# A state-space layer on eight cores: GpSimd's multiply by C over four tiles at once, with its other work in front of it

**Trace summary.** The page is one execution under the profiler, slowest core; times in us unless marked ns, Lnnn a source line. Parts: engine busy times, 40 slices in busy tenths (PEclk is TensorE's granted clock), DMA queues, the critical chain, the costliest instruction groups (busy, mean ns, idle before and its releaser), DMA issues. The chain is left out here.

```text
span 937.5 us, 10518 instructions; the slowest of 8 cores (914.2 to 937.5 us)
## 1 busy us (share of the span) xinstructions
PE 818.4 (87%) x3436; PEld 463.0 (49%) x3436; DVE 710.6 (76%) x923; ACT 478.7 (51%) x775; POOL 598.2 (64%) x461
## 2 busy tenths in 40 slices
PE   3898879899988758888898969999899898899898
PEld 3543334343322213333444438888778786555455
DVE  6789889998999989998999963474674552744665
ACT  5667666576564455565777735243343121344353
POOL 3177879998998868887999945133333480255163
PEclk9799769799755558857999988888888999988799
DMA  7324462082163730701712029523332459354001
GB/s 227 88 65 112 108 164 76 31 202 90 65 127 91 194 106 3 166 4 48 143 45 80 0 60 277 169 68 124 112 113 68 126 159 266 78 100 127 2 2 45
DMA packets 69158, 96.79 MB, mean 103 GB/s; under 512 B 7024, under 2 KB 29808, under 8 KB 69104
## 3 DMA queue, kind: packets, MB, share of 16 engines
q1 hardware_dynamic: 69104, 96.13, 38.3%
HBM read 67.46 MB, written 24.90 MB: 99 GB/s over the span
## 5 line engine op out<-in xcount | busy, mean ns | idle before, releaser
L494 POOL TENSOR_TENSOR s_hc<-s_h,s_C_in 128x512 f32<-128x512 f32 x256 | 328.3, 1306 | 76.2 <-DVE s_h L864 70.5
L700 ACT ACTIVATE s_dt_ps<-s_dt_ps,s_negA 128x512 f32<-128x512 f32 x256 | 167.5, 660 | 119.2 <-PE s_dt_ps L1057 113.7
L1057 PE MATMUL s_dt_ps<-s_both_in,s_spread 64*128 64x512 f32 x252 | 152.4, 605 | 25.5 <-DVE s_h L864 25.4
L1076 PE MATMUL s_dtx_ps<-s_both_in,s_spread 64*128 64x512 f32 x252 | 136.9, 577 | 37.8 <-DVE s_dtxB L847 37.0
L864 DVE TENSOR_TENSOR_SCAN s_h<-s_dt_ps,s_carry,s_dtxB 128x512 f32<-128x512 f32 x128 | 160.9, 1269 | 7.3 <-issue 7.3
L847 DVE TENSOR_TENSOR s_dtxB<-s_dtx_ps,s_B_in 128x512 f32<-128x512 f32 x224 | 149.9, 669 | 21.3 <-PE s_dtx_ps L1076 14.0
L864 DVE TENSOR_TENSOR_SCAN s_h<-s_dt_ps,s_dtxB 128x512 f32<-128x512 f32 x128 | 155.0, 1211 | 7.6 <-DVE s_dtxB L847 4.0
L1076 PEld LDWEIGHTS s_dtx_ps<-s_both_in,s_spread 64*128 64x128 f32 x252 | 52.1, 224 | 128.9 <-DVE s_dtxB L847 85.6
L1464 POOL TENSOR_TENSOR s_w_tail<-s_raw,s_w_head 128x1536 fp32r<-128x1536 f32 x14 | 50.1, 3576 | 99.6 <-ACT s_w_head L1360 99.6
L1057 PEld LDWEIGHTS s_dt_ps<-s_both_in,s_spread 64*128 64x128 f32 x252 | 55.5, 220 | 85.0 <-DVE s_h L864 75.4
L1084 PE MATMUL s_y_ps<-s_hc,s_gather 128*32 128x512 f32 x512 | 90.3, 786 | 2.9 <-POOL s_hc L494 2.9
(11 more groups left out here) (367 smaller groups left out, 1576.5 us busy)
## 6 DMA issues: line engine op xcount, KB each, us to landing
both_s<-s_parts SPq DMA_DIRECT2D x28, 256.0 KB, 3.0
s_both_in<-both_s SPq DMA_DIRECT2D x28, 256.0 KB, 6.6
s_C_in<-C_s SPq DMA_DIRECT2D x28, 256.0 KB, 8.2
s_k_stack<-k_s SPq DMA_DIRECT2D x12, 512.0 KB, 7.9
k_s<-s_kq_out SPq DMA_DIRECT2D x8, 512.0 KB, 4.0
s_raw<-gate_w SPq DMA_DIRECT2D x14, 256.0 KB, 3.8
s_raw<-up_w SPq DMA_DIRECT2D x14, 256.0 KB, 4.6
s_raw<-down_w SPq DMA_DIRECT2D x14, 256.0 KB, 4.9
```

What stands on the lines that cost most here:

```text
L494: nc.gpsimd.tensor_tensor(hc[:, w % 8], h[:, w % 8], C_in[:, it % 2, v % 4], ALU.mult).then_inc(multiplied, 1)
L700: nc.scalar.activation(decay(w), decay(w), ACT.Exp, scale=negA[:, i:i + 1]).then_inc(exp_done, 1)
L1057: nc.tensor.matmul(decay(w), spread[0:64, q], both_in[0:64, u, r, :], start=True, stop=True).then_inc(dt_ready, 1)
L1076: nc.tensor.matmul(dtx_ps[:, n % 2], spread[64:P, q], both_in[64:P, u, r, :], start=True, stop=True).then_inc(dtx_ready, 1)
```

**Old kernel.**

| what | us |
|---|---|
| median of 3 runs | 952.26 (944.42 to 957.01) |
| span of the profiled execution, slowest core | 937.5 (cores 914.2 to 937.5) |
| busy: TensorE, VectorE | 818.4, 710.6 |
| busy: GpSimd, ScalarE | 598.2, 478.7 |
| GpSimd's multiply by C, first and last start | 40.3, 548.6 |

**Computes.**

```python
def _selective_scan(x, dt, A, B, C):
    ...
    def step(h, inp):
        x_t, dt_t, B_t, C_t = inp
        dA = jnp.exp(dt_t[..., None] * A)
        h = dA * h + (dt_t * x_t)[..., None] * B_t[:, :, None, :]
        y = jnp.einsum('bgpn,bgn->bgp', h, C_t)
        return (h, y)
...
dt = jax.nn.softplus(dt_raw @ dt_proj_w.T + dt_proj_b)
...
y = _selective_scan(x, dt, A, Bm, Cm).reshape(b, l, D_INNER)
y = y + x.reshape(b, l, D_INNER) * D_param
y = y * jax.nn.silu(z)
```

**Change tried.** GpSimd goes through spans of tiles, 63 of four tiles and then 2, 1 and 1. For each span it does first its own dtx*B (of the tile seven ahead of the span's first) and the softplus operations or weight subtractions of all tiles of the span, and then one multiply by C over the whole span. `multiplied` now counts spans, so the waits on it are converted with `mults`.

```diff
+    SPANS = [(w, GROUP) for w in range(0, TILES_ALL - GROUP, GROUP)] + [(TILES_ALL - GROUP, 2), (TILES_ALL - 2, 1), (TILES_ALL - 1, 1)]
+    mults = lambda w: next(n + 1 for n, (start, count) in enumerate(SPANS) if w < start + count)
...
-                        sp.wait_ge(multiplied, TILES * (it - 1))
+                        sp.wait_ge(multiplied, mults(TILES * (it - 1) - 1))
...
-                for w in range(UP * HALF_TILES):
-                    t, i = divmod(w, HALF_TILES)
-                    it, v = divmod(w, TILES)
+                def times_c(start, count):
+                    it, v = divmod(start, TILES)
                     if v == 0 and it:
                         pool.wait_ge(cx_loaded[it % 2], cx_load(it))
-                    if w < REP:
-                        pool.wait_ge(A_ready, C_HEAD + w + 1)
-                    if w % GROUP == 0 and w >= 8:
-
-                        pool.wait_ge(summed, w // GROUP - 1)
-                    if w + LEAD in POSITION and pooled(w + LEAD):
-                        spread_b(w + LEAD)
-                    pool.wait_ge(scanned, w + 1)
-                    nc.gpsimd.tensor_tensor(hc[:, w % 8], h[:, w % 8], C_in[:, it % 2, v % 4], ALU.mult).then_inc(multiplied, 1)
+                    if start == 0:
+                        pool.wait_ge(A_ready, C_HEAD + REP)
+                    if start % GROUP == 0 and start >= 8:
+
+                        pool.wait_ge(summed, start // GROUP - 1)
+                    pool.wait_ge(scanned, start + count)
+                    slots = slice(start % 8, start % 8 + count)
+                    nc.gpsimd.tensor_tensor(hc[:, slots], h[:, slots], C_in[:, it % 2, v % 4:v % 4 + count], ALU.mult).then_inc(multiplied, 1)
+
+                def beside(w):
+
+                    t, i = divmod(w, HALF_TILES)
                     if t == 0:
...
+                for start, count in SPANS:
+                    ahead = start + GROUP + LEAD
+                    if start % GROUP == 0 and ahead in POSITION and pooled(ahead):
+                        spread_b(ahead)
+                    for w in range(start, start + count):
+                        beside(w)
+                    times_c(start, count)
...
-                        dve.wait_ge(multiplied, w - 7)
+                        dve.wait_ge(multiplied, mults(w - 8))
...
-                    pe.wait_ge(multiplied, GROUP * (g + 1))
+                    pe.wait_ge(multiplied, mults(GROUP * (g + 1) - 1))
```

**Estimate beforehand.** The prediction took the scan stage to be bound by VectorE's work per tile, with GpSimd following through a ring of eight tiles. It summed 952 - 6 + 3 = 949 us, with a range of 936 to 962 us.

**Effect.** The edit cost 1.5% of the run time.

| | before | after |
|---|---|---|
| median of 4 runs each, us | 950.89 (944.42 to 957.01) | 959.86 (956.79 to 962.79) |
| ratio after / before | | 1.0152, 95% interval 1.0107 to 1.0197 |
| profiled execution, us: slowest core's span | 937.5 | 957.8 (the execution's time 959.65) |
| cores' spans | 914.2 to 937.5 | 930.6 to 957.8 |
| first to last scan, mean of 8 cores | 509.2 | 523.1 |

A forecast was written before the change was run, and what follows sets the result against it.

The forecast's parts named there:

- What bounds the stage: Scan stage, about 40 to 550 us: VectorE's work per tile (scan 1.21 or 1.27 us, dtx*B 0.67) sets the pace.
- GpSimd's saving: GpSimd's multiply by C: four tiles cost about 4.71 us instead of 5.22, 32 us of busy time over 63 groups.
- Its worth, 6 us on the path: Scan stage: of GpSimd's 32 us saved, little lies on the path; the gain was put at 6 us.
- What the change adds, 3 us of waiting: Scan stage: later multiplies, softplus bursts in front of them and ScalarE's later softplus together lose 3 us.
- a ring of eight tiles that frees its places four at a time: Tiles of h: the fifth tile's scan after a group needs that group's whole multiply, leaving some 2.8 us.
- bursts of softplus: GpSimd, in front of the multiply: up to four operations, 5.2 + 4.7 = 9.9 us, just absorbed by idle time and slack.
- ScalarE's next start: ScalarE's next softplus, which waits for GpSimd's last operations on this one, may start a microsecond or two later.
- The strongest way to the other side: Seven softplus chains and eight weight-subtraction pairs each stop the scan some 1.7 us: 977 us; chance of over 2% slower 0.07.

**Why the prediction was wrong.**

It forecast a gain of 3 us, 952 to 949 us in a range of 936 to 962; the kernel became slower by 1.5% (950.9 to 959.9 us, and 1.4% on a second chip).

- **What bounds the stage: right.** VectorE's scans and dtx*B set the pace, and their durations didn't change (1212 and 1273 ns for the scan, 672 for dtx*B).
- **GpSimd's saving: right.** 4.71 us were estimated for four tiles, 4.58 measured; 32 us in all, 34 measured.
- **Its worth, 6 us on the path: not shown.** VectorE's idle time between first and last scan fell by 38.4 - 34.6 = 3.8 us, but instructions that stand still fill idle time, so this is no measure of the gain. In a version of the changed kernel in which the cause named below was removed for 28 of VectorE's instructions, idle time was 41.1 us. That version took 0.9972 times the time before (0.9954 to 0.9990), some 2.6 us less. A part or all of this comes from 13 small instructions that stood still at times in the kernel before too: they take 4.1 us in it and 2.1 us in that version. The runs show neither the 6 us gained nor the 3 us lost by itself.
- **What the change adds, 3 us of waiting: the step that failed.** It counted only waits on semaphores: a ring of eight tiles that frees its places four at a time, bursts of softplus, ScalarE's next start. Of such waits no growth was seen: VectorE idled 34.6 us in the changed kernel instead of 38.4. The step left out, and so put at nothing, that the two engines stand in each other's way inside their instructions. A product, subtraction, guard or copy of VectorE's that takes all its inputs from SBUF, and comes while a GpSimd instruction is running, ends only behind it. VectorE has 36 instructions with all inputs in SBUF in the stage (statistics aside), and together they went from 24.3 to 43.8 us, while the stage from first to last scan went from 509.2 to 523.1 us (means of eight cores). In the profiled cores the seven softplus guards went from 0.66 to 2.02 us each (0.75 to 1.65 as a mean of all cores), and a product of 128x4 numbers from 0.93 to 4.25 us. With 19 of the 36 replaced by instructions of the same size with only one input in SBUF, the changed kernel took 1.0014 times the time before (0.9981 to 1.0047), with the same long multiplies, waits on them and order; the kernel before with the same replacements took 1.0002 times. This is the main cause of the slowdown. With the multiply split into four instructions again, but standing together, the 36 took 33.5 us: about half of the added time in them goes with the length of one GpSimd instruction, and half with the multiplies' coming in one block, where before each waited for its own scan and VectorE's side work behind that scan often began first.
- **The strongest way to the other side, 977 us by bursts of GpSimd's side work that aren't absorbed: the direction, not the mechanism.** In the profiled core no scan of VectorE's is shown waiting for GpSimd, and VectorE idled 9.2 us in all before its scans. Softplus's operations and the weight subtractions put behind the multiply instead of in front of it do make such stops, with 103.1 us of idle time in VectorE, and cost 9%: that half of the change was needed for the other.

That a VectorE instruction with two SBUF inputs contends with a GpSimd instruction that reads SBUF is what the Trainium skill says on its page "SBUF — State Buffer", section "Who interferes with whom"; that the second to issue is blocked until the first is through, it says in the section "Summary: rules for kernel authors". The trace agrees: a guard that met a 4.56 us multiply ended 0.54 us behind its end, and one that began 0.23 us ahead of a multiply took its usual 0.67 us and made the multiply 1.58 us instead of 1.28.

What stays open is how the loss in the kernel's time divides between length and position. The ratios with four short instructions (1.0132, 1.0078 to 1.0187) and with one long (1.0141, 1.0115 to 1.0167, on another chip) can't be told apart, while the stages (517.3 and 522.9 us) differ. With four short ones, part of the loss lay behind the last scan (381.6 us instead of the 378.7 before the change), and why is not shown. It is also open what the change would be worth, gain or loss, if none of these instructions were held in either kernel.

**What to carry to other kernels.**

Before GpSimd's instructions are merged or lengthened, list VectorE's instructions with all inputs in SBUF in the same stretch, if VectorE bounds it: each may be held for as long as one GpSimd instruction lasts, however small it is. Such a hold appears in a profile as a longer duration of the held instruction and not as idle time, so compare the mean duration of the same line in both traces, and look for tiny shapes that take microseconds. Where one of two inputs of such an instruction can lie in PSUM, it is free of this (0.66 us beside the same long multiplies). Where it can't, put it right behind the semaphore that GpSimd's next instruction also waits for: in the profiled core of the kernel before, guards placed so began 0.16 to 0.23 us ahead of the multiply and took their usual 0.66 us.

**What the runs showed of the hardware that was not expected.**

- The hold doesn't depend on the size of the held work: instructions over 128x4 took 4.25 and 2.80 us beside multiplies of 4.58 us. A copy of 128x4, whose one input is in SBUF, took 0.93 us instead of 0.14 beside a softplus operation of GpSimd's.
- Not held, in the same places: the statistics over 128x512 (0.67 us) and reciprocals of 128x4 (0.18 us), whose one input is in SBUF, and products and subtractions whose second input was in PSUM (0.66 us).
- GpSimd's multiply over one, two and four tiles of 512 elements took 1.28 to 1.31, 2.35 and 4.58 us, that is about 1.1 us for each further tile.
- A row of four one-tile multiplies does not keep a VectorE instruction out to its end: a guard that came into one was held for about one of them (1.57 us for 0.66 of work). In the kernel before, on one core of eight, a subtraction was held through two one-tile multiplies that came close together (2.30 us).
